# Reordering the four engines' step in a nearest-neighbour attention kernel

## The chip, the cores and the metric

The kernel runs on one core of a Trainium2 chip. The metric is the device time of one execution in microseconds. TensorE (PE in the profile, PEld for its weight loads), VectorE (DVE), ScalarE (ACT), GpSimd (POOL) and SyncE (SP) run side by side and meet through semaphores; DVEq, POOLq and PEq are the queues (sequencers) of an engine.

## The reference

The input `x` is 32 images of 32 channels and 56 x 56 = 3136 points. A first layer adds a convolution whose weights differ at each point. The second layer, where the change lies, is this, for each image:

```python
pts = x.reshape(b, c, n).transpose(0, 2, 1)
p = p / jnp.maximum(jnp.linalg.norm(p, axis=1, keepdims=True), 1e-12)
dist = _pairwise_distance(p)
_, nn_idx = jax.lax.top_k(-dist, K)          # K = 16
nbr = pts[bidx, nn_idx]
...
logits = jax.nn.leaky_relu(cat @ W_att + b_att, negative_slope=0.1)
attn = jax.nn.softmax(logits, axis=2)
agg = jnp.sum(nbr * attn, axis=2)
hfeat = jnp.concatenate([pts, agg], axis=-1)
y = hfeat @ W_conv + b_conv
```

A logit of a pair is a term of the query plus a term of the neighbour, so no gather is needed: the kernel works with a 128 x 3136 matrix of scores and one of masked logits, in which all but the 16 nearest are pushed far down.

## The kernel before

`build` runs six stages one after the other: normalise_input, convolve, prepare, split_halves, attend, normalise_output. The change is in `attend` alone, which begins near 1.43 ms of the trace and ends near 11.46 ms.

`attend` takes 128 query points at a time, a tile: 25 tiles an image, 800 in all (`ALL`). One tile takes these steps, on four engines:

- PE, `score(t, quad)`, twice: four 392-column products (L953, fp32, then L957 with the halved squares) into the four first PSUM banks. Each call waits until ACT has copied the quad before it out of these banks.
- ACT, `copy_scores(t, quad)`, L1066: 128 x 1568 from PSUM to `scores`, of which there are two, by the tile's parity.
- DVE, `search(t, quad)`, L1163: seven MAX8 over 224 columns each; then `top_first` L1232, `drop_first` L1237, `top_second` L1242 find the 16 largest of the 112 candidates; the last one is the 16th score of each query.
- DVE, `lower_bound` L1247 and `set_bound` L1252 make two bounds a little under the 16th; `count_above` L1257 counts, with weights, the candidates at or over the lower one.
- PE, `add_doubts` L964: sums the count over the 128 queries. DVE, `ask_doubts` L1169, turns it into a whole number in SBUF; `settle_doubts` L1174 to L1188 loads it into a register and branches: where it isn't zero, an exact search follows (L1177 to L1184).
- DVE, `bar` L1193: one pass over `scores`, min(score - bound, 0).
- POOL, `clamp(t, k)` L900 and L903: for each half of the columns an elementwise pass that writes `masked`, then a DMA that adds the neighbours' shares. The low half starts after the count of the tile before (`doubt_ready`), the high half after `bar` of the tile before that (`barred`).
- DVE, `mask_low` L1200 and `mask_high` L1207: for each half, masked = -(masked + scores) with its running minimum, one tile behind `search`. ACT, `exponentiate` L1078: exp over 3136 columns, with the sum.
- PE, `turn(t, g)` L978 and L980: transposes `masked` in seven groups (six of four blocks, the last of one) into two PSUM banks in turn; ACT, `copy_turned` L1093, copies each group out.
- PE, `aggregate` L998: 50 products for the weighted sum. PE, `spread_inverse` L988, ACT, `copy_inverse` L1074, and DVE, `invert_total` L1212 and `normalise` L1221, divide by the sum. Every four tiles `convolve_1x1` L1011 and L1012 follows on PE and `copy_y` on ACT; SP loads and stores.

The order on each engine is written by hand in its `body(tile)`; `tile(k)` is the tile k steps back, `tile(-1)` the one to come. Each body is unrolled over 50 tiles (two images) and looped with `Fori` by `each_step`; the first 8 and the last 50 steps are unrolled outside the loop. At the seventh tile of an image SP loads the next image (`next_batch`, 14 DMAs), and `begin_batch` on ACT makes the queries' own terms at an image's first tile.

A wait that stands alone in a queue is written as `gate`:

```python
    engine.wait_ge(sem, value)
    engine.sem_inc(passed, 1)
```

Of the kernel before, what the change touches and what calls it, by code (L numbers as in the profile page):

```python
# [13 lines left out]
N = H * W  # L14
# [3 lines left out]
P = 128  # L18
# [602 lines left out]
NORM_LAG = 5  # L621
# [66 lines left out]
def attend(nc, feat, unit, pieces, share, steep, table, W_emb, b_emb, W_att, b_att, W_conv, b_conv, y):  # L688
# [18 lines left out]
    MARGIN = 1.0e12  # L707
    TINY = 2.0 ** -22
# [4 lines left out]
    with ExitStack() as stack:  # L713
# [16 lines left out]
        low_top = enter(nc.sbuf_tensor("low_top", [P, 2], FP32))  # L730
        best = enter(nc.sbuf_tensor("best", [P, NEIGHBOURS], FP32))
        bound = enter(nc.sbuf_tensor("bound", [P, 2], FP32))
        bound_low = enter(nc.sbuf_tensor("bound_low", [P, 2], FP32))
        over = enter(nc.sbuf_tensor("over", [P, 2], FP32))
        under = enter(nc.sbuf_tensor("under", [P, 2], FP32))
        margin = enter(nc.sbuf_tensor("margin", [P, 2], FP32))
# [37 lines left out]
        low_masked = enter(nc.semaphore("a_low_masked"))  # L774
# [159 lines left out]
        def _(pe):  # L934
# [79 lines left out]
            def body(tile):  # L1014
                here, coming, past, older = tile(0), tile(-1), tile(3), tile(SUM_LAG)
                if older:
                    turn(older, 5)
                if coming:
                    score(coming, 0)
                if older:  # L1020
                    turn(older, 6)
                if past:
                    turn(past, 0)
                    turn(past, 1)
                if tile(Y_LAG) and tile(Y_LAG).ends_group():
                    convolve_1x1(tile(Y_LAG))
                if here:
                    add_doubts(here)
                if past:
                    turn(past, 2)  # L1030
                if older:
                    spread_inverse(older)
                if coming:
                    score(coming, 1)
                if past:
                    turn(past, 3)
                if older:
                    aggregate(older)
                if past:
                    turn(past, 4)  # L1040

# [3 lines left out]
        def _(act):  # L1045
# [3 lines left out]
            def begin_batch(t):  # L1049

                act.wait_ge(bias_ready, 1)
                act.wait_ge(batch_in[t.half], t.pair(16 * LOADS, 16 * LOADS))
                nc.scalar.activation(minus_own[:, t.half, 0:TILES - 1], rows[:, t.half, 0:TILES - 1, C], ACT.Identity,
                                     bias=att_bias[:, 0:1], scale=-1.0).then_inc(own_ready, 1)
                nc.scalar.activation(minus_own[:, t.half, TILES:TILES + 1], rows[:, t.half, TILES:TILES + 1, C], ACT.Identity,
# [397 lines left out]
```

## Time and profile before

| | |
|---|---|
| median of 3 runs | 11595.12 us (11594.07 to 11595.4) |
| the profiled execution | 11598.23 us, its span 11596.5 us |
| `attend` | about 10.0 ms of it, 800 tiles |
| busy share of the span | DVE 82%, PE 77%, ACT 70%, POOL 43% |

The profile is one execution. Its page gives busy time by engine and by group of instructions with what ended the idle time before them; the trace behind it is read as a timeline of a few tiles, as sums over a stretch, and by line. A row of a timeline begins with its start and its duration; "x7" says that seven instructions were merged, and square brackets give the idle time of the engine before it and what ended it. An instruction's own duration and the distance to the next one's start differ, since the ends overlap.

### The profile page before, as it was taken

How to read it: one execution, taken by the hardware profiler on the slowest of the kernel's cores; microseconds unless marked ns; L12 is line 12 of the kernel's file. 1: busy time of each engine (PE TensorE's matmuls, PEld its weight loads, DVE VectorE, ACT ScalarE, POOL GpSimd, SP SyncE). 2: the span in 40 equal slices, each digit the busy share in tenths (PEclk: the TensorE clock that was granted, in tenths of full speed). 3: DMA queues.
4: the chain of work that ended last, by engine and by line, in shares of the span. 5: the costliest groups of instructions: out<-in, count | busy, mean ns of one | idle time of the engine just before them, and what ended most of it. 6: DMA issues, size and time to landing. Idle time of an engine off the chain costs nothing. (4 is left out here: it accounts for less than half of the span.)

```text
span 11596.5 us, 331616 instructions
## 1 busy us (share of the span) xinstructions
PE 8956.0 (77%) x114762; PEld 6411.4 (55%) x114762; DVE 9543.5 (82%) x24722; ACT 8100.1 (70%) x10793; POOL 4929.9 (43%) x3642
## 2 busy tenths in 40 slices
PE   4885578788787888878788887888887878878875
PEld 3664355555555555555555555555555555555553
DVE  1001599999989999999999898989999999989997
ACT  3332377777777777777777777777777777767765
POOL 1221044444444444444444444444444444444442
PEclk9887889999999999999999999999999999989998
DMA  8666867777777777777777777777776777767766
GB/s 203 174 179 173 263 140 153 153 153 151 148 150 150 151 154 148 147 149 152 152 148 154 150 153 145 155 150 151 154 150 140 151 148 146 154 137 156 156 126 208
DMA packets 460414, 1818.08 MB, mean 157 GB/s; under 512 B 166244, under 2 KB 174052, under 8 KB 442084
## 3 DMA queue, kind: packets, MB, share of 16 engines
q0 software_dynamic: 252672, 1380.97, 58.6%
q1 hardware_dynamic: 206020, 414.62, 13.4%
q8 instruction: 1023, 16.76, 0.6%
q14 instruction: 699, 5.73, 0.2%
HBM read 404.97 MB, written 105.90 MB: 44 GB/s over the span
## 5 line engine op out<-in xcount | busy, mean ns | idle before, releaser
L900 POOL TENSOR_SCALAR masked<-steeps,minus_own 128x1568 f32<-128x1568 f32 x1600 | 2498.6, 1562 | 4345.1 <-DVE rest L1257 3622.8
L1163 DVE MAX8 found<-scores 128x8 f32<-128x224 f32 x11200 | 3493.5, 374 | 501.7 <-ACT scores L1066 473.0
L1093 ACT ACTIVATE turned_sb<-psum 128x512 f32<-128x512 f32 (+1 forms) x5600 | 2894.7, 555 | 513.1 <-PE psum L978 419.6
L1066 ACT ACTIVATE scores<-psum 128x1568 f32<-128x1568 f32 x1600 | 2361.6, 1476 | 1098.9 <-PE psum L957 835.8
L980 PE MATMUL psum<-ident_a,masked 128*128 128x128 f32 x19200 | 2719.2, 286 | 72.0 <-issue 67.9
L980 PEld LDWEIGHTS psum<-ident_a,masked 128*128 128x128 f32 x19200 | 2415.2, 197 | 519.3 <-issue 518.2
L903 POOL DMA_DIRECT2D masked<-shares_a x1600 | 2221.1, 1388 | 973.9 <-POOL masked L900 909.8
L978 PE MATMUL psum<-ident_a,masked 128*128 128x128 f32 (+1 forms) x10400 | 1769.3, 285 | 756.0 <-ACT turned_sb L1093 721.7
L1078 ACT ACTIVATE masked<-masked,minus_top 128x3136 f32<-128x3136 f32 x800 | 2337.2, 2922 | 0.0
L978 PEld LDWEIGHTS psum<-ident_a,masked 128*128 128x128 f32 (+1 forms) x10400 | 1107.7, 140 | 1512.5 <-issue 1439.3
L953 PE MATMUL psum<-points 32*128 32x392 f32 x12800 | 1580.4, 564 | 25.9 <-DMA rows<-table 16.7
L1200 DVE CUSTOM_DVE_ANT_0 masked<-masked,scores 128x1568 f32<-128x1568 f32 x800 | 1419.0, 1774 | 196.1 <-DMA masked<-shares_a 195.6
L998 PE MATMUL psum<-turned_sb,rows 128*32 128x128 f32 (+1 forms) x40000 | 1515.3, 280 | 1.1 <-issue 0.6
L1207 DVE CUSTOM_DVE_ANT_0 masked<-masked,scores,low_top 128x1568 f32<-128x1568 f32 x800 | 1480.3, 1850 | 0.2 <-DVE low_top L1200 0.2
L1193 DVE TENSOR_SCALAR scores<-scores,bound 128x3136 f32<-128x3136 f32 x800 | 1463.4, 1829 | 16.7 <-DVEq L1186 12.0
L998 PEld LDWEIGHTS psum<-turned_sb,rows 128*32 128x32 f32 (+1 forms) x40000 | 1135.7, 112 | 270.2 <-issue 178.0
L964 PE MATMUL psum<-ones,above 128*1 128x1 f32 x1600 | 150.8, 163 | 1177.3 <-DVE rest L1257 1174.7
L964 PEld LDWEIGHTS psum<-ones,above 128*1 128x1 f32 x1600 | 86.1, 80 | 1437.5 <-issue 1436.0
L1074 ACT ACTIVATE inverse_sb<-psum 128x128 f32<-128x128 f32 x800 | 222.4, 278 | 876.9 <-PE psum L988 876.5
L339 DVE COPY conv_sb<-conv_ps 128x128 f32 x196 | 57.1, 292 | 894.7 <-PE conv_ps L308 894.7
L327 ACT ACTIVATE w_turned<-w_ps 96x384 f32<-96x384 f32 x784 | 347.8, 486 | 595.1 <-PE w_ps L286 590.8
L953 PEld LDWEIGHTS psum<-points 32*128 32x128 f32 x12800 | 518.1, 189 | 230.7 <-issue 47.3
(148 smaller groups left out, 6610.9 us busy)
## 6 DMA issues: line engine op xcount, KB each, us to landing
masked<-shares_a POOLq DMA_DIRECT2D x1600, 784.0 KB, 7.2
w_in<-in_L_conv_weight_dram POOLq DMA_DIRECT2D x392, 144.0 KB, 3.4
w_in<-in_L_conv_weight_dram SPq DMA_DIRECT2D x392, 144.0 KB, 3.6
points<-unit SPq DMA_DIRECT2D x128, 392.0 KB
shares_a<-share SPq DMA_DIRECT2D x32, 1568.0 KB
steeps<-steep SPq DMA_DIRECT2D x64, 784.0 KB, 6.7
windows<-xg SPq DMA_DIRECT2D x42, 928.0 KB, 14.0
xg<-padded SPq DMA_DIRECT2D x16, 812.0 KB, 18.3
```

The costliest lines, as they stand in the source:

```text
L900: nc.gpsimd.tensor_scalar(masked[:, t.ring, cols], steeps[:, cols], -NEVER, minus_own[:, t.half, at:at + 1], ALU.min, ALU.max).then_inc(cl ...
L903: pool.dma_start(masked[:, t.ring, cols], shares[:, t.half, cols], accum_op=ALU.add).then_inc(slope_in[t.par], 16)
L953: nc.tensor.matmul(ps[:, r * BANK:r * BANK + SCH], points[C * r:C * (r + 1), t.half, t.queries()], points[C * r:C * (r + 1), t.half, at:at ...
L978: last = nc.tensor.transpose(out, block, ident[:])
L980: last = nc.tensor.matmul(out, block, ident[:], start=True, stop=True)
L998: last = nc.tensor.matmul(ps[q:q + C, SUM_BANK:SUM_BANK + P], rows[0:width, t.half, j, 0:C], turned_sb[0:width, t.par, j, :], start=j < PE ...
L1066: nc.scalar.activation(scores[:, t.par, quad * QUAD:(quad + 1) * QUAD].rearrange("p (a b) -> p a b", b=SCH), ps[:, 0:PER * BANK].rearrange ...
L1078: nc.scalar.activation(masked[:, t.ring, :], masked[:, t.ring, :], ACT.Exp, bias=minus_top[:, t.ring:t.ring + 1], scale=-1.0, accum_out=to ...
L1093: nc.scalar.activation(turned_sb[0:high, t.par, g * GROUP:g * GROUP + width // P, :].rearrange("p a b -> p (a b)"), ps[0:high, bank:bank + ...
L1163: n = step(nc.vector.max(found[:, t.par, c, :], scores[:, t.par, c * PART:(c + 1) * PART]))
L1193: nc.vector.tensor_scalar(s, s, bound[:, 0:1], 0.0, ALU.subtract, ALU.min).then_inc(barred, 1)
L1207: nc.vector.tensor_tensor_reduce(m, m, scores[:, t.par, HALF:N], -1.0, low_top[:, t.par:t.par + 1], ALU.add, ALU.min, minus_top[:, t.ring: ...
```

## The change

PE's step before was: turn(s-4, 5), score(s+1, 0), turn(s-4, 6), turn(s-3, 0 and 1), the 1x1 convolution where due, add_doubts(s), turn(s-3, 2), spread_inverse(s-4), score(s+1, 1), turn(s-3, 3), aggregate(s-4), turn(s-3, 4). It becomes: score(s+1, 0), aggregate(s-4), turn(s-3, 4 to 6), turn(s-2, 0 and 1), the 1x1 convolution, score(s+1, 1), add_doubts(s), spread_inverse(s-3), turn(s-2, 2 and 3).

ACT's step becomes: copy_y where due, copy_scores(s+1, 0), copy_turned(s-2, 0 and 1), copy_scores(s+1, 1), copy_inverse(s-3), exponentiate(s-1), copy_turned(s-2, 2 to 6). The queries' own terms are made at the twenty-first tile of the image before (`NEXT_OWN`).

On DVE the two mask halves become one instruction over 3136 columns, behind search(s, 1) as before, so top_first now follows the whole of it. The first quad's copy waits for `masked_ready` (the whole) in place of `low_masked`. Two bound instructions become one; `bar` uses the 16th score itself; normalise and invert_total take tiles one step younger; five of the seven MAX8 of search(s+1, 0), in place of two, stand ahead of ask_doubts, two, in place of five, behind it.

```diff
 # PE
             def body(tile):
-                here, coming, past, older = tile(0), tile(-1), tile(3), tile(SUM_LAG)
-                if older:
-                    turn(older, 5)
+                here, coming, fresh, past, older = tile(0), tile(-1), tile(2), tile(3), tile(SUM_LAG)
                 if coming:
                     score(coming, 0)
...
+                if coming:
+                    score(coming, 1)
                 if here:
                     add_doubts(here)
...
 # ACT
                 if used is not None:
-                    if quad == 0:
-                        act.wait_ge(low_masked, used.count(1, 1))
-                    else:
-                        act.wait_ge(masked_ready, used.count(1, MASKED_FREE + 1))
+                    act.wait_ge(masked_ready, used.count(1, MASKED_FREE + 1))
...
                 if coming:
                     copy_scores(coming, 0, tile(1))
+                if fresh:
+                    copy_turned(fresh, 0, tile(4))
+                    copy_turned(fresh, 1)
+                if coming:
+                    copy_scores(coming, 1, None)
...
                 if tile(1):
                     exponentiate(tile(1))
...
+                if fresh:
+                    for g in range(2, T_GROUPS):
+                        copy_turned(fresh, g)
 # DVE
+                m = masked[:, t.ring, :]
+                nc.vector.tensor_tensor_reduce(m, m, scores[:, t.par, :], -1.0, -NEVER, ALU.add, ALU.min,
+                                               minus_top[:, t.ring:t.ring + 1]).then_inc(masked_ready, 1)
...
-                return step(nc.vector.scalar_tensor_tensor(bound_low[:], over[:], last, margin[:], ALU.mult, ALU.subtract))
-                return step(nc.vector.scalar_tensor_tensor(bound[:], under[:], last, bound_low[:], ALU.mult, ALU.min))
+                return step(nc.vector.tensor_scalar(bound[:], last, MARGIN, None, ALU.subtract))
...
-                nc.vector.tensor_scalar(s, s, bound[:, 0:1], 0.0, ALU.subtract, ALU.min).then_inc(barred, 1)
+                nc.vector.tensor_scalar(s, s, last, 0.0, ALU.subtract, ALU.min).then_inc(barred, 1)
...
                 if coming:
-                    search(coming, 0, 0, 2)
+                    search(coming, 0, 0, 5)
                 if here:
                     ask_doubts(here)
                 if coming:
-                    search(coming, 0, 2)
+                    search(coming, 0, 5)
                 if here:
                     settle_doubts(here)
                     bar(here)
```

`MARGIN` goes from 1.0e12 to 2.0e12 and the relative part of the bound is gone.

## Rows read from the trace of the kernel before

**Rows 1.** The page: busy time, share of the span, instructions of each engine.
```profile
PE 8956.0 (77%) x114762; PEld 6411.4 (55%) x114762; DVE 9543.5 (82%) x24722; ACT 8100.1 (70%) x10793; POOL 4929.9 (43%) x3642
```

**Rows 2.** DVE's groups from 1500 to 11300 us: busy, mean ns, idle before.
```profile
L1193 DVE TENSOR_SCALAR scores<-scores,bound 128x3136 f32<-128x3136 f32 x782 | 1430.3, 1829 | 15.0 <-DVEq L1186 10.4 <-DVE bound L1184 2.1
...
L1200 DVE DVE_READ_ACCUMULATOR2_ANT low_top<- 128x1 f32 x782 | 63.7, 81 | 34.2 <-issue 34.2
...
L1179 DVE MAX8 best<-scores 128x8 f32<-128x3136 f32 x13 | 44.6, 3428 | 0.4
```

**Rows 3.** Timeline, one undisturbed tile: start, us, engine, line [idle before].
```profile
6008.80 2.15 DVE L1163 MAX8 found<-scores 128x8 f32<-128x224 f32 x7
...
6010.87 1.78 DVE L1200 CUSTOM_DVE_ANT_0 masked<-masked,scores 128x1568 f32<-128x1568 f32 x1
...
6012.57 0.28 DVE L1232 MAX8 best<-found 128x8 f32<-128x112 f32 x1
6012.84 1.85 DVE L1207 CUSTOM_DVE_ANT_0 masked<-masked,scores,low_top 128x1568 f32<-128x1568 f32 x1
...
6014.62 0.08 DVE L1207 DVE_READ_ACCUMULATOR2_ANT minus_top<- 128x1 f32 x1
...
6014.88 1.47 ACT L1066 ACTIVATE scores<-psum 128x1568 f32<-128x1568 f32 x1
...
6016.50 0.69 DVE L1163 MAX8 found<-scores 128x8 f32<-128x224 f32 x2 [0.28 <-ACT scores L1066]
...
6017.10 0.13 DVE L1169 TENSOR_SCALAR doubts<-psum 1x1 uint32<-1x1 f32 x1
...
6017.54 0.94 PE L953 MATMUL psum<-points 32*128 32x392 f32 x8
...
6018.58 1.16 PE L980 MATMUL psum<-ident_a,masked 128*128 128x128 f32 x8
...
6018.63 1.82 DVE L1193 TENSOR_SCALAR scores<-scores,bound 128x3136 f32<-128x3136 f32 x1
...
6020.48 2.15 DVE L1163 MAX8 found<-scores 128x8 f32<-128x224 f32 x7
```

**Rows 4.** Timeline, PE, the 1x1 convolution and what follows it.
```profile
6026.76 1.05 PE L1011 MATMUL psum<-agg,y_agg 128*32 128x512 f32 x2
...
6028.71 0.19 PE L964 MATMUL psum<-ones,above 128*1 128x1 f32 x2
```

**Rows 5.** Timeline, a copy of scores that waited for the mask of the low half.
```profile
1638.50 0.08 DVE L1200 DVE_READ_ACCUMULATOR2_ANT low_top<- 128x1 f32 x1
...
1638.67 1.48 ACT L1066 ACTIVATE scores<-psum 128x1568 f32<-128x1568 f32 x1 [10.12 <-DVE low_top L1200]
```

**Rows 6.** Timeline, DVE, the last tile, which has no search behind ask_doubts.
```profile
11453.51 0.14 DVE L1169 TENSOR_SCALAR doubts<-psum 1x1 uint32<-1x1 f32 x1 [0.52 <-PE psum L964]
11454.85 1.85 DVE L1193 TENSOR_SCALAR scores<-scores,bound 128x3136 f32<-128x3136 f32 x1 [1.20 <-DVEq L1186]
```

**Rows 7.** Line 1174, DVE's queue: duration in ns, min/median/max.
```profile
L1174 DVEq TENSOR_LOAD <-doubts x800: 302/305/999, 1445.5 to 11453.8; - x160
```

**Rows 8.** Timeline, PE, score at a lower granted clock, and what follows it.
```profile
1853.12 1.69 PE L953 MATMUL psum<-points 32*128 32x392 f32 x8
...
1855.07 1.22 PE L980 MATMUL psum<-ident_a,masked 128*128 128x128 f32 x4
```

**Rows 9.** Stretches: length; busy of PE, PEld, DVE, ACT, POOL; clock, DMA share, GB/s.
```profile
6000.00:6011.70 11.70, 9.28 (x120) 6.84 (x116) 11.33 (x31) 9.32 (x13) 6.07 (x5) 1.00 0.69 139
...
1852.00:1860.00 8.00, 8.00 (x83) 5.82 (x82) 6.18 (x14) 4.94 (x5) 5.11 (x4) 0.63 0.80 149
```

**Rows 10.** Waits from 1500 to 11300 us: us in total, times, longest.
```profile
DVE masked L1200 <- DMA masked<-shares_a: 186.7, 39, 6.9
```

**Rows 11.** Timeline around the loop's jump back, DVE.
```profile
2170.01 0.08 DVE L1200 DVE_READ_ACCUMULATOR2_ANT low_top<- 128x1 f32 x1 [2.64 <-issue]
...
2178.26 0.69 DVE L1163 MAX8 found<-scores 128x8 f32<-128x224 f32 x2 [4.59 <-ACT scores L1066]
```

More of the change, by code:

```diff
@@ L706, in attend @@
     NEVER = -3.0e38
[L707 to L708 removed]
+    MARGIN = 2.0e12
+    NEXT_OWN = 20
     OWN = TILES
@@ L729, in attend @@
         weight8 = enter(nc.sbuf_tensor("weight8", [P, PARTS, H8], FP32))
-        low_top = enter(nc.sbuf_tensor("low_top", [P, 2], FP32))
         best = enter(nc.sbuf_tensor("best", [P, NEIGHBOURS], FP32))
[L732 to L736, printed above, removed]
+        bound = enter(nc.sbuf_tensor("bound", [P, 1], FP32))
         above = enter(nc.sbuf_tensor("above", [P, 1], FP32))
@@ L1040, in body @@
                     turn(past, 4)
+                    turn(past, 5)
+                    turn(past, 6)
+                if fresh:
+                    turn(fresh, 0)
+                    turn(fresh, 1)
+                if tile(Y_LAG) and tile(Y_LAG).ends_group():
+                    convolve_1x1(tile(Y_LAG))
+                if coming:
+                    score(coming, 1)
+                if here:
+                    add_doubts(here)
+                if past:
+                    spread_inverse(past)
+                if fresh:
+                    turn(fresh, 2)
+                    turn(fresh, 3)
             each_step(pe, body)
@@ L1047, in _, with load_own, first_batch, next_batch @@
             nc.scalar.activation(att_bias[:], ps[:, 0:1], ACT.Copy, scale=-STEEP).then_inc(bias_ready, 1)
[L1049 removed]
+            def load_own(half, loads):
                 act.wait_ge(bias_ready, 1)
[L1052 to L1053 removed]
+                act.wait_ge(batch_in[half], loads)
+                nc.scalar.activation(minus_own[:, half, 0:TILES - 1], rows[:, half, 0:TILES - 1, C], ACT.Identity,
                                      bias=att_bias[:, 0:1], scale=-1.0).then_inc(own_ready, 1)
[L1055 removed]
+                nc.scalar.activation(minus_own[:, half, TILES:TILES + 1], rows[:, half, TILES:TILES + 1, C], ACT.Identity,
                                      bias=att_bias[:, 0:1], scale=-1.0).then_inc(own_ready, 1)
+            def first_batch():
+                load_own(0, 16 * LOADS)
+            def next_batch(t):
+                load_own(1 - t.half, t.pair(16 * LOADS, 16 * LOADS * (1 + t.half)))
             def copy_scores(t, quad, used):
@@ L1135, in _ @@
             nc.vector.memset(weight8[:], 1.0).then_inc(chain, 1)
-            for k in range(2):
-                nc.vector.memset(over[:, k:k + 1], 1.0 + (k + 1) * TINY).then_inc(chain, 1)
-                nc.vector.memset(under[:, k:k + 1], 1.0 - (k + 1) * TINY).then_inc(chain, 1)
-                nc.vector.memset(margin[:, k:k + 1], (k + 1) * MARGIN).then_inc(chain, 1)
             dve.wait_ge(const_loaded, 16 * (6 + PER))
-            dve.wait_ge(chain, 9)
+            dve.wait_ge(chain, 3)
             nc.vector.memset(weight8[:, :, H8 - 1:H8], float(NEIGHBOURS)).then_inc(chain, 1)
             nc.vector.tensor_scalar(spread[:], spread[:], emb_bias[:, 0:1], None, ALU.mult).then_inc(spread_ready, 1)
-            dve.wait_ge(chain, 10)
+            dve.wait_ge(chain, 4)
             dve.sem_clear(chain)
             steps = [0]
+            last = best[:, NEIGHBOURS - 1:NEIGHBOURS]
             def step(instruction):
@@ L1183, in settle_doubts @@
                     nc.vector.tensor_scalar(s, s, -1.0, None, ALU.mult).then_inc(exact, 1)
-                    nc.vector.memset(bound[:], 1.0e38).then_inc(exact, 1)
+                    nc.vector.memset(last, 1.0e38).then_inc(exact, 1)
                 with dve.Else():
```

74 lines of the change are left out of this document (15 added, 59 removed).

## Prediction

> **What bounds the kernel now.** I read the busy shares first, then DVE's groups over the steady stretch, then one tile's timeline, then the waits. DVE is the busiest, 82% [rows 1], and ACT needs 8100.1 / 800 = 10.1 us a tile at most, a bound from above since the other stages are in it. From 1500 to 11300 us there are 782 tiles [rows 2], so 9800 / 782 = 12.53 us each. An undisturbed tile takes 6020.48 - 6008.80 = 11.68 us [rows 3], so 0.85 us a tile, 665 us in all, is disturbance, for which I look further down.
>
> In the undisturbed tile DVE idles once, 0.28 us, for the copy of the first quad [rows 3]. This copy is late because of a loop through two engines, seen by the order in the code: DVE's count releases PE's add_doubts, behind which stand spread_inverse and score(s+1, 1), then ACT's second copy, exp, the rest of the turned groups, and the next tile's first copy, for which DVE waits. DVE and this loop set the pace together.
>
> **Edit 1: PE and ACT reordered.** The second products no longer stand behind the count, so the loop is cut. What is late next is a shorter path. The first quad's copy now waits for the whole mask. Call T the start of the accumulator read behind the mask. ACT starts 1638.67 - 1638.50 = 0.17 after it [rows 5], copies for 1.47 (6014.88 to 6016.35), and MAX8 starts 0.15 after that [rows 3]: S = T + 1.79. I take it that ACT is free at T; its 10.1 us leave some 1.6 us a tile, and its two known waits (0.3 for the second products, 0.7 for the turned groups across two banks, estimates from the 1.04 us of a score and four transposes) fit in. DVE's own small instructions from T to the search take less: 6012.57 to 6012.84 for top_first, and from the end of mask_high to the search 6016.22 - 6014.62 = 1.60 (the wait's 0.28 taken off 6016.50), less 0.26 for a bound instruction, in all 1.61. So DVE waits 0.18 where it waited 0.28.
>
> **Edit 2: one mask.** The low half takes 6012.57 - 6010.87 = 1.70 to the next start, 0.08 less than its own 1.78; the high half 6014.62 - 6012.84 = 1.78 [rows 3]. No row has a mask of 3136 columns. A MAX8 over as many takes 3.43 [rows 2], less the same 0.08 gives 3.35; twice 1.70 less a fixed part saved once, at most 0.14, gives 3.26. I take 3.33, near the MAX8. Gain 3.48 - 3.33 = 0.15, bounds 0.1 and 0.2.
>
> **Edit 3: one bound instruction.** 0.26 us less on DVE, but the search waits for ACT anyway (0.18 before counting a shorter form). Worth nothing by itself, and 0.26 at most were ACT's copy not there. The smaller margin could change how often the exact search runs. It ran 13 times [rows 2]. I worked the scores out again from the inputs: 12 of these tiles have eight or more of the 16 nearest in one part of 224 columns, which no margin changes, and both bounds give the same tiles. So 13 stay.
>
> **Edit 4: five MAX8 ahead of the question, two behind.** This one costs. Behind ask_doubts the queue must see the number, load it, branch and clear a semaphore before bar may start. The last tile shows this path bare: 11454.85 - 11453.51 = 1.34 us [rows 6]. Today five MAX8 hide it: 6018.63 - 6017.10 = 1.53 [rows 3]. With two behind, 0.65 us of work is left to hide 1.34, and bar comes 0.69 later than DVE's work alone would let it. Five MAX8 take 5/7 of 2.07 = 1.48, so bar starts at S + 1.48 + 1.34 = S + 2.82, where it is S + 2.13 now. What is queued behind the wait on DVE is bar, and behind it the next search and mask; POOL's high clamp waits for bar.
> Does the number come in time? Score starts 0.15 after the copy, that is at S; the next instruction on PE starts 1.04 later (6017.54 to 6018.58) and add_doubts takes 0.19 [rows 3, 4], so the number is there at S + 1.27, with 0.2 to spare. The 1x1 convolution now stands ahead of this score; it takes 1.95 [rows 4], but PE has about 2.4 us from the last turned group to the mask's end plus copy, so it is covered; if that cover were gone, it would cost up to 1.95 every fourth tile.
>
> [...]
>
> **Sum.** Bar to search 1.75 (its 1.82 less an overlap as the mask's; the 6020.48 - 6018.63 = 1.85 [rows 3] has 0.1 of waiting for ACT's second copy), seven MAX8 2.07, mask 3.33, T to S 1.79, S to bar 2.82: 11.76 us a tile. An undisturbed tile was 11.68: it gets no shorter. The gain is in the disturbed ones, since PE and ACT now have slack. Over the 782 tiles:
> - 782 x 11.76 = 9196.
> - The mask's wait for the shares while the next image loads stays, 187 [rows 10], plus 13, since 32 times the mask is asked for some 0.4 us sooner after its DMA.
> - DVE's fetch after the loop's jump stays, 34 [rows 2, 11].
> - 13 exact searches: three passes of 3.43, one of 1.83, and 0.3 between, 12.4 each, 161 [rows 2].
> - The loop's jump also stalls PE and ACT; DVE waited 4.59 for a copy [rows 11], 15 times some 69. Between 0 and 69; I take 50, as PE must still fetch.
> - After a stall PE's granted clock is at its lower level (0.63 as a mean, against 1.00) [rows 9], and score then takes 1855.07 - 1853.12 = 1.95 [rows 8]; the number comes 0.7 after the question. 45 stalls (32 loads of an image, 13 exact searches), 30.
> Together 9671 in place of 9800: 129 us less. The queries' own terms, two small instructions of ACT, move away from the image's first tile; only POOL waits for them, and it is busy 43% [rows 1]: nothing. No DMA is moved, and SP's and POOL's queues keep their order. From the profiled execution, 11598.2 - 129 = 11469, and the median lies 3 below it: **11,466 us**, 1.1% less.
>
> **Rivals.**
> [...]
> [...]
> *No change: the exposed branch eats all.* If ACT isn't free at T, by 0.15 us a tile (a turned group late), the pace is 11.92: 11,466 + 125 = 11,591.
> *More.* If the jump costs only DVE's 34 and the clock stays up after stalls, 80 less: 11,386.
>
> **How the numbers follow.** Forecast 0.62 (own range 11,410 to 11,550), more 0.08, no change 0.12, late number 0.13, load's floor 0.02, others slower 0.03 (more exact searches, 12.4 each). The range goes from 11,385 to 11,610 and leaves out the slower cases. About 0.2% (23 us) is what a measurement can tell from no change. Faster 0.71, same 0.12, slower 0.17.
>
> **What would show it.** In the profile after: bar follows the doubts instruction by 1.34 with DVE idle some 0.7 before it, released by its own queue (about 540 us in total); the mask takes about 3.41 and the first MAX8 of a tile comes 1.79 behind its accumulator read; idle before the second quad's search is near zero; undisturbed tiles at 11.76, all alike; 13 exact searches. Wrong would be: bar waiting for PE (late number), the first copy waiting for turned groups rather than the mask, or a wait for the shares that has grown.

## The result: 0.25% slower, and the profile after

The changed kernel takes 11617.74 us (median, 11607.92 to 11632.28), the kernel before beside it on the same chip 11591.2 us. The ratio is 1.0025, 95% interval 1.0016 to 1.0035: some 26 us slower, where 125 us faster was forecast. The profiled execution has a span of 11606.2 us, that of before 11596.5.

First the page of the changed kernel, its busy shares (beside [rows 1]).

```profile
PE 8878.9 (77%) x114762; PEld 6492.5 (56%) x114762; DVE 9232.4 (80%) x22316; ACT 8108.1 (70%) x10793; POOL 4807.2 (41%) x3642
```

DVE has 311 us less to do, and the kernel is no shorter, so DVE must stand idle for as much more. An undisturbed tile on DVE and ACT, by the timeline (beside [rows 3]; the start, the duration, and in brackets the idle time before and its releaser):

```profile
6009.42 0.08 DVE L1187 DVE_READ_ACCUMULATOR2_ANT minus_top<- 128x1 f32 x1
...
6009.54 1.48 ACT L1061 ACTIVATE scores<-psum 128x1568 f32<-128x1568 f32 x1 [1.28 <-DVE minus_top L1187]
...
6010.49 0.15 DVE L1225 TENSOR_SCALAR bound<-best 128x1 f32<-128x1 f32 x1
6010.68 0.34 DVE L1230 SCALAR_TENSOR_TENSOR rest<-found,bound,weight 128x112 f32<-128x112 f32 x1
...
6011.16 1.57 DVE L1150 MAX8 found<-scores 128x8 f32<-128x224 f32 x5
6011.16 0.94 PE L947 MATMUL psum<-points 32*128 32x392 f32 x8 [1.39 <-ACT scores L1061]
...
6012.64 0.13 DVE L1156 TENSOR_SCALAR doubts<-psum 1x1 uint32<-1x1 f32 x1
...
6013.93 1.85 DVE L1180 TENSOR_SCALAR scores<-scores,best 128x3136 f32<-128x3136 f32 x1 [0.57 <-DVEq L1173]
```

From the accumulator read to the first MAX8 it is 6011.16 - 6009.42 = 1.74 us, forecast 1.79. The bare path from the question to bar is 6013.93 - 6012.64 = 1.29, of which 0.57 is idle. The next mask's read comes at 6021.10, so the tile takes 11.68 us, where 11.76 was forecast. The tile of [rows 3] took 11.68 too, but it was no typical one. The next bars of the two kernels, before and after:

```profile
6030.49 1.82 DVE L1193 TENSOR_SCALAR scores<-scores,bound 128x3136 f32<-128x3136 f32 x1
6042.40 1.82 DVE L1193 TENSOR_SCALAR scores<-scores,bound 128x3136 f32<-128x3136 f32 x1
...
6025.63 1.85 DVE L1180 TENSOR_SCALAR scores<-scores,best 128x3136 f32<-128x3136 f32 x1 [0.60 <-DVEq L1173]
```

Before, a tile took 6030.49 - 6018.63 = 11.86 and 6042.40 - 6030.49 = 11.91 us; after, 6025.63 - 6013.93 = 11.70. Over all 800 tiles the distance from one bar to the next has a median of 11.90 us before and 11.71 after; 110 of them lay within 0.05 us of 11.68 before, 426 after. So the plain tile did get shorter, by 0.19 us or some 150 us in all, and the rarer tiles lost it again.

What DVE waited for between 1500 and 11300 us: us in total, times, and the longest. First after:

```profile
DVE scores L1180 <- DVEq L1173: 507.8, 768, 1.7
DVE masked L1187 <- DMA masked<-shares_a: 161.3, 30, 7.1
DVE doubts L1156 <- PE psum L958: 91.5, 170, 1.4
DVE found L1150 <- issue: 71.3, 14, 5.5
DVE agg L1201 <- PE psum L1006: 67.5, 31, 3.3
DVE found L1150 <- ACT scores L1061: 46.7, 56, 3.2
```

and the same view of the kernel before:

```profile
DVE found L1163 <- ACT scores L1066: 445.7, 958, 5.7
DVE masked L1200 <- DMA masked<-shares_a: 186.7, 39, 6.9
DVE low_top L1200 <- issue: 34.2, 14, 2.8
...
DVE scores L1193 <- DVEq L1186: 10.4, 35, 0.4
DVE doubts L1169 <- PE psum L964: 5.1, 20, 0.3
```

The wait for the first copy is gone (445.7 to 46.7), as the reordering promised. In its place stand the bare branch (10.4 to 507.8), the number that comes late (5.1 to 91.5) and the wait of `normalise` for the convolution (none to 67.5). The row of the loop's jump grows too (34.2 to 71.3), but mostly because the stall is counted at another place: the three tiles around a jump took 119.8 us more than three median tiles before, summed over 14 jumps, and 119.2 after. Over the same 9800 us there are 781 tiles in place of 782.

### The profile page after: what moved, and what is told of

It reads as the page before. It is cut to its first block and busy times, and to the rows that moved or that the text cites. A ratio compares the mean times of both kernels' runs of the same rounds, so it can differ in the third digit from the quotient of the medians.

```text
span 11606.2 us, 327612 instructions
## 1 busy us (share of the span) xinstructions
PE 8878.9 (77%) x114762; PEld 6492.5 (56%) x114762; DVE 9232.4 (80%) x22316; ACT 8108.1 (70%) x10793; POOL 4807.2 (41%) x3642
## 5 line engine op out<-in xcount | busy, mean ns | idle before, releaser
L1088 ACT ACTIVATE turned_sb<-psum 128x512 f32<-128x512 f32 (+1 forms) x5600 | 2810.8, 550 | 798.0 <-PE psum L972 495.6
L1187 DVE CUSTOM_DVE_ANT_0 masked<-masked,scores 128x3136 f32<-128x3136 f32 x800 | 2728.6, 3411 | 169.5 <-DMA masked<-shares_a 169.2
L974 PE MATMUL psum<-ident_a,masked 128*128 128x128 f32 x19200 | 2713.4, 287 | 0.1
L947 PE MATMUL psum<-points 32*128 32x392 f32 x12800 | 1611.1, 571 | 1186.3 <-ACT scores L1061 1152.8
L897 POOL DMA_DIRECT2D masked<-shares_a x1600 | 2103.7, 1315 | 974.3 <-POOL masked L894 889.2
L974 PEld LDWEIGHTS psum<-ident_a,masked 128*128 128x128 f32 x19200 | 2465.8, 201 | 42.6 <-issue 0.3
L972 PE MATMUL psum<-ident_a,masked 128*128 128x128 f32 (+1 forms) x10400 | 1782.2, 287 | 881.8 <-ACT turned_sb L1088 879.4
L1180 DVE TENSOR_SCALAR scores<-scores,best 128x3136 f32<-128x3136 f32 x800 | 1484.1, 1855 | 523.0 <-DVEq L1173 520.9
L972 PEld LDWEIGHTS psum<-ident_a,masked 128*128 128x128 f32 (+1 forms) x10400 | 1188.9, 143 | 1237.4 <-issue 1229.3
L992 PE MATMUL psum<-turned_sb,rows 128*32 128x128 f32 (+1 forms) x40000 | 1502.7, 277 | 37.3 <-issue 36.8
L992 PEld LDWEIGHTS psum<-turned_sb,rows 128*32 128x32 f32 (+1 forms) x40000 | 1117.9, 110 | 604.4 <-issue 602.4
L947 PEld LDWEIGHTS psum<-points 32*128 32x128 f32 x12800 | 560.8, 196 | 1557.9 <-issue 1478.9
L951 PE MATMUL psum<-halves_a,minus 3*128 3x392 bf16 x6400 | 593.6, 336 | 0.0
L239 POOL DMA_DIRECT2D w_in<-in_L_conv_weight_dram x392 | 190.3, 490 | 702.3 <-PE w_ps L286 701.3
L308 PE MATMUL conv_ps<-windows,w_turned 96*32 96x32 f32 x18816 | 377.8, 238 | 127.8 <-issue 125.5
L286 PE MATMUL w_ps<-ident_c,w_in 128*96 128x128 f32 x2352 | 396.5, 311 | 92.9 <-DMA w_in<-in_L_conv_weight_dram 64.7
```

What stands on the lines that cost most here:

```text
L897: pool.dma_start(masked[:, t.ring, cols], shares[:, t.half, cols], accum_op=ALU.add).then_inc(slope_in[t.par], 16)
L947: nc.tensor.matmul(ps[:, r * BANK:r * BANK + SCH], points[C * r:C * (r + 1), t.half, t.queries()], points[C * r:C * (r + 1), t.half, at:at ...
L972: last = nc.tensor.transpose(out, block, ident[:])
L974: last = nc.tensor.matmul(out, block, ident[:], start=True, stop=True)
L992: last = nc.tensor.matmul(ps[q:q + C, SUM_BANK:SUM_BANK + P], rows[0:width, t.half, j, 0:C], turned_sb[0:width, t.par, j, :], start=j < PE ...
L1088: nc.scalar.activation(turned_sb[0:high, t.par, g * GROUP:g * GROUP + width // P, :].rearrange("p a b -> p (a b)"), ps[0:high, bank:bank + ...
```

## The experiments

The ratio of each run is to the kernel before on the same chip. These medians of the kernel before lie between 11583 and 11592 us, so a difference between two runs on different chips can be some us off. Beside them I give DVE's waits over the stretch from 1500 to 11300 us; the faster a kernel is, the more tiles lie in it, and in experiments 2, 6, 7, 9 and 10 the end of `attend` too. All but the two that say so (3 and 10) edit the changed kernel. Most edits also moved PE's granted clock: of this stretch 812 us are at its lower level (0.50 of full speed) before, 956 after the change, 683 in experiment 1, 682 in 2, 1242 in 3 and 625 in 10 (sums of the trace's clock records). How much of a run's difference is the clock's was separated in experiments 5 to 7 alone.

**1. Four and three.** The search's MAX8 split 4 and 3 in place of 5 and 2 around the question.

```diff
-                    search(coming, 0, 0, 5)
+                    search(coming, 0, 0, 4)
...
-                    search(coming, 0, 5)
+                    search(coming, 0, 4)
```

> The changed kernel with four MAX8 ahead of ask_doubts and three behind, in place of five and two; nothing else. Theory (the queue's path from the question to the bar, 1.30 us, is bare with two MAX8 behind it): in a tile without the 1x1 convolution the number is there 1.27 us after the first MAX8, so the question moves from 1.48 to 1.27 and the bar with it, and the undisturbed tile goes from 11.68 to 11.47; tiles with the convolution stay, as the number is late in them anyway. Some 600 tiles by 0.2: 120 us less than the changed kernel, 11,500. Rival (the 0.57 us before the bar is the price of the bar's own form, or of a full queue, and not of the path behind the question): the bar stays where it is and the time within 25 us of the changed kernel's 11,618.

11484.4 us, ratio 0.9906 (0.989 to 0.9923): 133 us less than the changed kernel, 0.17 a tile, from one MAX8 moved.

```profile
DVE scores L1180 <- DVEq L1173: 295.9, 778, 1.4
...
DVE doubts L1156 <- PE psum L958: 132.9, 199, 1.6
```

212 us of the branch's idle time go, and 41 of them come back as waiting for the number, which the question now asks for 0.2 us sooner. The bare branch costs about what the forecast said. With the score ahead of the count, a question asked sooner still waits for the number.

**2. The count ahead of the score.** `add_doubts` moved ahead of score(s+1, 1), and the split back at 2 and 5.

```diff
+                if here:
+                    add_doubts(here)
                 if coming:
                     score(coming, 1)
-                if here:
-                    add_doubts(here)
...
+                    search(coming, 0, 0, 2)
...
+                    search(coming, 0, 2)
```

> The changed kernel with add_doubts ahead of score(s+1, 1) on PE, behind the 1x1 convolution as before, and the MAX8 split back at two and five. Theory (the second products ahead of the count are what makes the question late, and the late question is what eats the gain): the number comes about 0.4 us after the first MAX8, the bar 2.13 after it in place of 2.78, an undisturbed tile takes 11.0 to 11.1 in place of 11.68. In convolution tiles the number still waits for the convolution, and ACT's slack (1.28 us a tile) is nearly used up. Between 300 and 450 us less, about 11,250. Rival (the old loop from the count through the second products, ACT's copies and exp comes back, since score waits behind the count again): 11.68 a tile as in the kernel before, 11,590. Second rival (the number is late through PE's clock): question to number over 1 us in most tiles, 11,600.

11373.64 us, ratio 0.9815 (0.9798 to 0.9832): 244 us less than the changed kernel. Its waits:

```profile
DVE found L1150 <- ACT scores L1061: 262.0, 296, 5.8
...
DVE doubts L1156 <- PE psum L958: 145.0, 132, 1.4
DVE agg L1201 <- PE psum L1006: 93.4, 31, 4.7
```

The branch is hidden again (30.3 us in all), and 478 us of idle time with it. By the time of the kernel about half comes back: DVE waits 215 us more for the copy, 54 for the number and 26 for the convolution in `normalise`, which now also waits 57 for `aggregate`. The convolution still stands ahead of the count. Two edits stand in this run, and their shares weren't separated; that the count's place behind the score is what forces the dear split is argued from the order, and from experiment 1.

**3. Five and two in the old order.** The kernel before, with only the split changed.

```diff
-                    search(coming, 0, 0, 2)
+                    search(coming, 0, 0, 5)
...
-                    search(coming, 0, 2)
+                    search(coming, 0, 5)
```

> The kernel before with one edit: five MAX8 ahead of ask_doubts and two behind. Theory (bare path): DVE's part of the pace grows by 0.6 us, the loop through PE and ACT is a chain over two tiles that has DVE's part in it once, so 0.3 a tile: 11.68 becomes about 12.0, and the time 240 us more, 11,835; the bound from above is 0.65 a tile, 12,110. Rival (the split costs nothing; other parts of the change ate the gain): within 25 us of 11,591.

11887.66 us, ratio 1.0257 (1.0239 to 1.0274): 298 us more.

```profile
DVE scores L1193 <- DVEq L1186: 480.5, 752, 1.2
DVE found L1163 <- ACT scores L1066: 306.5, 346, 6.6
```

The price of the branch is nearly that of the changed kernel (0.64 us each, there 0.66), and the wait for the copy gives 139 back. The split is dear in both orders. The 298 us also hold a lower clock (1242 us at the lower level in place of 812), which this run doesn't price apart.

**4. The convolution two groups back.** `Y_LAG` 6 to 5 and `COPY_LAG` 7 to 6, so that `normalise`, which the change made a step younger, no longer meets in its own step the convolution that frees its buffer.

```diff
-Y_LAG = 6
-COPY_LAG = 7
+Y_LAG = 5
+COPY_LAG = 6
```

> The changed kernel with the 1x1 convolution and its copy one step sooner alone (lags 5 and 6 for 6 and 7), its place in PE's step unchanged. Theory: the 31 waits of normalise for the convolution two groups back, 67 us in all, are gone and nothing else: 11,551. Rival (the wait hides behind another one, the clock or the shares): within 20 us of 11,618.

11552.7 us, ratio 0.9967 (0.9956 to 0.9979): 65 us less than the changed kernel. The row of L1201 behind L1006, 67.5 us, is gone from the waits; `normalise` waits 19.7 us for `aggregate` (L992) in its place.

**5. The convolution behind the count as well.** The same, and the convolution behind `spread_inverse`.

```diff
-                if tile(Y_LAG) and tile(Y_LAG).ends_group():
-                    convolve_1x1(tile(Y_LAG))
...
                 if past:
                     spread_inverse(past)
+                if tile(Y_LAG) and tile(Y_LAG).ends_group():
+                    convolve_1x1(tile(Y_LAG))
```

> The changed kernel with the 1x1 convolution behind spread_inverse in place of ahead of score(s+1, 1), and one step sooner, its copy too (lags 5 and 6; behind spread_inverse it can't stay at lag 6, since normalise waits for it in the same step); the question stays at five and two and the count behind the second products. Theory: the 92 us in which the question waited for the number go down to what the lower clock after stalls makes of them, some 25, and the 67 us in which normalise waited for a convolution are gone: 135 us less than the changed kernel, 11,483. Rival (PE's slack is used up by the move, turned groups come late and ACT's first copy with them): not below 11,550.

11821.87 us, ratio 1.0179 (1.014 to 1.0218): the expectation missed by over 300 us, and its rival (not below 11,550) had the direction. The four runs spread from 11744 to 11864 us, and the trace is of the slowest. The number does come in time (26.6 us of waiting), yet the kernel is 269 us slower than experiment 4. A tile with a convolution, by its timeline:

```profile
5957.03 0.19 PE L958 MATMUL psum<-ones,above 128*1 128x1 f32 x2
...
5957.73 1.92 PE L1005 MATMUL psum<-agg,y_agg 128*32 128x512 f32 x2
...
5959.58 1.91 PE L1006 MATMUL psum<-own_feat,y_own 33*32 33x512 f32 x2
...
5962.33 1.91 PE L974 MATMUL psum<-ident_a,masked 128*128 128x128 f32 x8
...
5971.59 1.57 DVE L1150 MAX8 found<-scores 128x8 f32<-128x224 f32 x5 [3.12 <-ACT scores L1061]
```

and the windows of the step before it and of the convolution (busy time by engine, then PE's granted clock, DMA share, GB/s):

```profile
5945.31:5957.73 12.42, 9.74 (x123) 7.25 (x119) 11.64 (x31) 9.85 (x13) 7.04 (x5) 0.98 0.68 135
5957.73:5963.60 5.87, 5.87 (x15) 2.54 (x15) 5.28 (x11) 4.59 (x5) 4.57 (x4) 0.50 0.42 85
```

The granted clock is 0.50 all through the convolution and the two turned groups behind it. These are late, ACT's copies of them are late, and the next tile's first copy, which stands behind, costs DVE 3.12 us. What PE did before the clock fell is in the timeline: it stood idle for 1.44 us (5954.55 to 5955.99) and then worked on a score, the count and the inverse; by the windows the clock is 1.00 up to 5957.34 and 0.50 from there, 0.39 us before the convolution's first product. With the convolution ahead of the score, as in the changed kernel, that idle time is filled. But the tile before has the same idle time, 1.41 us, and the clock behind it is 0.98, so the idle time alone doesn't explain the fall.

Of the 190 full convolutions (512 columns) that another tile follows, 86 ran at the lower level here, and none in experiment 4 or in the changed kernel. Behind those 86 the next tile, from bar to bar, took 16.18 us in the median, behind the others 12.40, where a plain one takes 11.69. That is (16.18 - 12.40) x 86 = 325 us, enough for the whole difference of 269 from experiment 4, of whose tiles those with a convolution took 12.29. From 1500 to 11300 us, 1399 us are at the lower level here, 843 in experiment 4, 956 in the changed kernel and 812 in the kernel before. That the convolution's place costs clock in this order, and that the clock costs the time, is shown; why it falls behind some convolutions and not behind others stays open.

**6. Both: the count ahead and the convolution last.** Experiment 2 with the edits of 5.

> The changed kernel with four edits: add_doubts ahead of score(s+1, 1), the split back at two and five, the 1x1 convolution behind spread_inverse, and the convolution and its copy one step sooner (lags 5 and 6 for 6 and 7). Theory: as count first, and in addition the number is never behind the convolution (92 us of waiting gone) and DVE's normalise doesn't wait for the last convolution of an image (67 us gone). Undisturbed tiles 11.0 to 11.1, about 11,150. Rival (PE has no slack left: the convolution behind the score only moves its 1.95 us onto the turned groups, and through ACT onto the next first copy): no better than count first alone, 11,250, with ACT's first copy of scores waiting for itself and not for the mask.

11307.09 us, ratio 0.9758 (0.9741 to 0.9776), 67 less than experiment 2. The number is waited for once (0.5 us), but ACT's first copy is waited for 443.2 us. Here the clock isn't the reason: with the count ahead of the score, 177 of the 190 full convolutions ran at the upper level though they stand at the same place, and the tile behind them took 12.82 us, where a plain one takes 11.0. The convolution's 2 us on PE's path are enough to make that copy late.

**7. The convolution in two parts.** Experiment 6 (the lines below are against its order on PE; the new functions and ACT's order are left out), with the half of the convolution that reads the tile's own features ahead of the count, where PE is idle anyway, the half that reads `agg` behind `spread_inverse`, and `copy_y` behind the first copy of the scores.

```diff
+                if tile(Y_LAG) and tile(Y_LAG).ends_group():
+                    convolve_own(tile(Y_LAG))
                 if here:
                     add_doubts(here)
                 if coming:
                     score(coming, 1)
                 if past:
                     spread_inverse(past)
                 if tile(Y_LAG) and tile(Y_LAG).ends_group():
-                    convolve_1x1(tile(Y_LAG))
+                    convolve_agg(tile(Y_LAG))
```

> The version with all four edits (11,307), with two more: the convolution's half that needs only the loaded features stands ahead of add_doubts, where PE waits 0.7 us for the count anyway, and the other half behind spread_inverse; ACT's copy of its result stands behind the first copy of scores and not ahead. Theory (in that version convolution tiles are bound by PE's 1.95 and ACT's 0.59 ahead of the first copy, 443 us of DVE's waiting for it): 0.7 + 0.59 less in some 225 tiles where that isn't hidden, half of it in effect: 100 to 200 us less, 11,150. Rival (PE and ACT are bound by the turned groups' banks, not by these): within 40 us of 11,307.

11085.01 us, ratio 0.9567 (0.9551 to 0.9583): 4.3% faster than the kernel before and 222 us faster than experiment 6. The granted clock over the whole span is 0.947, after the change 0.934, and in experiment 6 already 0.948, so these 222 us aren't the clock's. They go with the wait for the first copy, which falls from 443.2 to 156.2 us. Its waits:

```profile
DVE found L1157 <- ACT scores L1068: 156.2, 223, 6.0
...
DVE scores L1187 <- DVEq L1180: 29.4, 71, 1.5
```

and the rows that bound a tile of it, 6014.37 - 6003.27 = 11.10 us:

```profile
6003.27 0.07 DVE L1194 DVE_READ_ACCUMULATOR2_ANT minus_top<- 128x1 f32 x1
...
6005.15 0.19 PE L958 MATMUL psum<-ones,above 128*1 128x1 f32 x2 [0.59 <-DVE rest L1237]
...
6005.66 1.54 DVE L1157 MAX8 found<-scores 128x8 f32<-128x224 f32 x5
...
6007.21 1.85 DVE L1187 TENSOR_SCALAR scores<-scores,best 128x3136 f32<-128x3136 f32 x1
...
6014.37 0.08 DVE L1194 DVE_READ_ACCUMULATOR2_ANT minus_top<- 128x1 f32 x1
```

Bar follows the fifth MAX8 with no idle time in front. This is the change's reordering, with the count back in front and the convolution out of its way.

**8. The mask in halves.** The changed kernel with `mask_low` and `mask_high` as before, `top_first` between them, and the first copy released by the low half.

> The changed kernel with the mask in two halves again, top_first between them, and the first quad's copy waiting for the low half alone; the one bound operation stays. Theory (the whole mask and the single bound operation give nothing, because the first copy then has to wait for the whole mask): from the mask's start to the next search 3.33 + 1.74 = 5.07 with the whole one, 1.70 + 0.27 + 1.78 + 1.33 = 5.08 with halves; the time within 20 us of 11,618. Rival as I had it in the forecast (the one mask gives 0.15 a tile): 120 us more, 11,738.

11463.03 us, ratio 0.9891 (0.9874 to 0.9907): 155 us faster than with the whole mask, where my theory and its rival gave nothing of the kind. The first copy in its timeline, behind the low half:

```profile
6008.92 1.48 ACT L1066 ACTIVATE scores<-psum 128x1568 f32<-128x1568 f32 x1 [1.24 <-DVE low_top L1192]
...
6011.99 1.56 DVE L1155 MAX8 found<-scores 128x8 f32<-128x224 f32 x5
```

From the mask's start (6007.06) to the search it is 4.93 us on DVE's own instructions alone. With the whole mask it is 6011.16 - 6006.09 = 5.07, since the copy can't start before the whole is done. So 0.14 a tile, 110 us, is lost by one mask, not won. Most of the rest is in the late number: 36.8 us in place of 91.5.

**9. Halves with the count first.** Experiments 2 and 7 with the mask in halves.

> What is left of the change when the mask is in halves, add_doubts stands ahead of the second products and the question at two and five: the order of copies and turned groups, the younger lags and the one bound operation. Theory: the order is worth its gain, and the whole mask and the late question took it: 11,374 (count first) less up to 100 for the halves, 11,290. Rival (ACT isn't free at the low half's end at this pace): 11,374.

11386.3 us, ratio 0.9824 (0.9808 to 0.984), 13 over experiment 2. It is also the change with neither the five-and-two split, nor the whole mask, nor the score ahead of the count: what is left of the reordering, with the bound operation, is only 27 us under the bound operation alone (experiment 10 below).

> The version with the convolution in two parts (11,085) with the mask in two halves again. Theory (a whole mask makes the first copy late by what it saves and more, 0.13 a tile at a free ACT): up to 100 us less, 11,000, if ACT is free at the low half's end; at its pace of 11.0 ACT is nearly used up, so I expect some 60, 11,025. Rival (ACT isn't free before the whole mask's end): within 25 us of 11,085.

11105.36 us, ratio 0.9584 (0.9568 to 0.96), 20 over experiment 7. Halves gain nothing in this order, and the intervals of the ratios overlap in both pairs. In the second, DVE waits 73.7 us for the number, where with the whole mask it waits 22.3: it comes to the question sooner and PE doesn't. The price of one mask holds only in the order of the change.

**10. One bound operation in the kernel before.** All of the change's third edit (`bar` on the 16th score too), and nothing else.

```diff
-                    n = lower_bound(n)
                     n = set_bound(n)
...
-                return step(nc.vector.scalar_tensor_tensor(bound[:], under[:], last, bound_low[:], ALU.mult, ALU.min))
+                return step(nc.vector.tensor_scalar(bound[:, 0:1], last, 2.0 * MARGIN, None, ALU.subtract))
```

> The kernel before with the one bound operation alone (and the bar on the 16th score itself). Theory (the old pace is a loop over two tiles through DVE once and through PE and ACT once, and the bound lies on DVE's part ahead of the count): half of 0.26 a tile, 100 us less, 11,488. Rival, as in my forecast (the search waits for ACT anyway, so it is worth nothing): within 25 us of 11,588.

11413.18 us, ratio 0.9846 (0.983 to 0.9862): 179 us less, 0.23 a tile, more than was expected. DVE's path to the search gets shorter by 0.32 us (worked out under 11), yet DVE only waits longer for the copy:

```profile
DVE found L1163 <- ACT scores L1066: 591.0, 900, 8.2
```

So the gain doesn't come from DVE's own path to the search. My reading is that the count behind the bound starts the loop through PE and ACT, and all that stands ahead of the count is on the path of DVE and of the loop alike. The median tile does fall from 11.90 to 11.66 us. This mechanism is argued and not shown, and so is its size: the theory gave some half of it, and the clock rose too (625 us at the lower level in place of 812).

**11. Two bound operations in the changed kernel.**

```diff
+                    n = lower_bound(n)
                     n = set_bound(n)
```

> The changed kernel with the two bound operations of the old one (and bar back on last, as in the change), to price the bound operation in the new order. Theory: in the new order the bound operation stands on DVE's own run between top_second and the count, and nothing hides it, so each of 782 tiles pays about 0.13 us, 100 us in all: 11,717 us, ratio to the kernel before 1.011. Rival: the count is also what releases PE and through it ACT's first copies, as in the old order, and the price is the 179 us that one operation fewer gave there: 11,797 us, ratio 1.018. If the doubt's path (scores to ask) hides it, nothing: 11,618 us.

11662.83 us, ratio 1.007 (1.0053 to 1.0087): 45 us over the changed kernel, or 53 by the two ratios. All three expectations missed. The rows show why: the search starts when the count's read has ended and no longer waits for the copy.

```profile
6009.31 0.22 DVE L1234 SCALAR_TENSOR_TENSOR bound_low<-over,best,margin 128x2 f32<-128x2 f32 x1
...
6009.82 0.33 DVE L1244 SCALAR_TENSOR_TENSOR rest<-found,bound,weight 128x112 f32<-128x112 f32 x1
...
6010.08 1.56 DVE L1159 MAX8 found<-scores 128x8 f32<-128x224 f32 x5
```

The pair takes 6009.82 - 6009.31 = 0.51 to the count, the single operation of the changed kernel 6010.68 - 6010.49 = 0.19: 0.32 more. From the accumulator read (6008.25) the search now starts after 1.83, in the changed kernel after 1.74. So 0.09 is on the path and 0.23 in the shadow of the copy, 70 us in all; 41.6 of it is won back where DVE asks later for a late number (49.9 us in place of 91.5). That makes 28, with 45 to 53 measured; the rest is open. The same edit is thus worth 179 us in the old order and some 50 in the new one.

## Why the prediction was wrong

**What held.** The loop is cut, and ACT is free when the mask ends: it idles 1.28 us there. The first copy sets the search, 1.74 us behind the mask (1.79). The whole mask takes 3.33 from start to read (3.33), which is 3.40 - 3.33 = 0.07 under twice the low half of [rows 3]; the 0.14 that the forecast set as a bound on this part was its estimate. The bare branch is 1.29 (1.34), idle 0.57 a tile (0.69), released by DVE's own queue; experiments 1 and 3 priced it from both sides. 13 exact searches ran. The undisturbed tile is 11.68 (11.76), 0.08 x 782 = 63 us better than forecast.

**The base was misread.** I took one tile of 11.68 for the pace of the kernel before and called the other 665 us disturbance. Its median tile was 11.90, so some 170 of the 665 were the plain tile's, as the loop that edit 1 cuts would explain; "it gets no shorter" was wrong, and an undisturbed tile of 11.76 is itself a gain. The sum doesn't use the 665, so its result doesn't rest on this. But the disturbed tiles, which the forecast took to get cheaper, were in sum some 500 us over the median tile before and 670 after. (The chances also add up to 0.70, 0.12 and 0.18, not 0.71, 0.12 and 0.17.)

**The load's floor.** The forecast gives it 0.02, and no run shows such a term: the register load takes 306 ns in the median of 800 after the change (L1161 on DVE's queue) and 305 before [rows 7], and the bare path with it is 1.29.

**The step that failed: the disturbed tiles.** I had 9671 - 9196 = 475 us in them, and a mean of 12.55 less 11.68 for 781 tiles makes 680. The rows above account for nearly all of it:

| | forecast | after |
|---|---|---|
| exact searches | 161 | 161 (13 of them) |
| wait for the shares | 200 | 161 |
| the number late | 30 | 92 |
| `normalise` behind the convolution | 0 | 68 |
| loop's jump, and copies after stalls | 84 | 71 + 47 |
| branch over 0.57 a tile | 0 | 508 - 768 x 0.57 = 70 |
| sum | 475 | 670 |

(680 - 475) - 63 = 142 us over the forecast; the median came out 152 over it.

- **The number late.** I wrote that PE has about 2.4 us ahead of the score and that the convolution is covered. PE has 1.39, by the bracket on the row of L947 above. I had counted the last turned group as a short one; the odd groups, products with the identity (L974), take 1.06 us where the transposes (L972) take 0.63. That is 0.43 of the 1.0 us that was missing; the prediction doesn't show how it came to 2.4, so the rest stays open. A late tile of the changed kernel, by its timeline:

```profile
5716.86 1.06 PE L974 MATMUL psum<-ident_a,masked 128*128 128x128 f32 x8
5717.85 1.05 PE L1005 MATMUL psum<-agg,y_agg 128*32 128x512 f32 x2
5718.42 1.57 DVE L1150 MAX8 found<-scores 128x8 f32<-128x224 f32 x5
5718.82 1.04 PE L1006 MATMUL psum<-own_feat,y_own 33*32 33x512 f32 x2
5719.80 0.94 PE L947 MATMUL psum<-points 32*128 32x392 f32 x8
5720.84 0.19 PE L958 MATMUL psum<-ones,above 128*1 128x1 f32 x2
5721.07 0.15 DVE L1156 TENSOR_SCALAR doubts<-psum 1x1 uint32<-1x1 f32 x1 [1.08 <-PE psum L958]
```

  The convolution takes 5719.80 - 5717.85 = 1.95 us as forecast. In a tile where PE is on time it pushes the score by 1.95 - 1.39 = 0.56, of which 0.2 is spare; in this one, which follows a score at the lower clock (1.53 us for its first products at 5710.67, in place of 0.94), DVE loses 1.08. I had named the price of lost cover, up to 1.95 every fourth tile, and then given it no chance. Of the 170 waits for the number, 114 have a full convolution in the 6 us before the question, all at the upper clock level, and make 58 us. The other 56 have none there but time at the lower level, and make 33, about what the forecast had for them (30). So the convolution's cover is the term that was missing. The forecast gave 0.13 to a late number, and its sum had 0.7 for one behind a score at the lower clock. At that price it would have taken 129 / 0.7 = 184 tiles to lose the whole gain; 170 lose 0.54 on average, most of them behind the convolution and at the upper clock.
- **`normalise`.** `NORM_LAG` 5 to 4 stands in the diff, and I took a step younger as free. Its `agg` buffer is freed by the convolution of two groups before, which PE reaches later in the same step: 31 waits, 67.5 us. Experiment 4 gave 65 back. A lag that moves has to be followed to who frees the buffer, not only to who fills it.
- **The branch and the queue.** Once the question's path is bare, whatever slows the queue shows too. Once in each turn of the loop bar comes another microsecond late at the same place:

```profile
5186.64 1.85 DVE L1180 TENSOR_SCALAR scores<-scores,best 128x3136 f32<-128x3136 f32 x1 [1.53 <-DVEq L1173]
...
5806.27 1.85 DVE L1180 TENSOR_SCALAR scores<-scores,best 128x3136 f32<-128x3136 f32 x1 [1.49 <-DVEq L1173]
```

  These are 619.6 us apart, one turn of 50 tiles. Before, five MAX8 stood over such places, and bar waited 10.4 us for the queue in all. At the jump itself DVE stood 2.64 us [rows 11] and now

```profile
2169.76 2.15 DVE L1150 MAX8 found<-scores 128x8 f32<-128x224 f32 x7 [5.28 <-issue]
```

  but it then waits less for ACT's copy, and the jump costs the same: from the bar ahead of it to the bar behind it, 2180.39 - 2159.78 = 20.61 us before and 2183.41 - 2162.63 = 20.78 after. So the 71 in the table is no dearer jump; the two rows of its line, 118 us, have to be read together, and the forecast's 84 was too small for them. That the stall is a fetch of instructions, as the forecast has it, no run shows: from 2160 to 2170 us the two instruction queues (q8 and q14) moved 6 packets before and 5 after, where the mean of 10 us is 1.5 in both, but nothing in the traces ties DVE's or PE's idle time to them.

**Edits 2 and 3.** One mask was to gain 0.15 a tile, and costs 0.14 in this order (experiment 8). The DVE time saved was right, and it lay behind the copy, for which it moved the release from the low half to the whole. The bound operation I called worth nothing, since the search waits for ACT anyway. In the new order this is nearly so, some 50 us (experiment 11). In the old order it gave 179 us (experiment 10); the kernel before therefore had a gain in the smallest edit, and the other edits together lost it again. From 11413, the kernel before with that edit, the rest of the change costs 205 us. By means over all tiles of those two traces (experiment 10 and the changed kernel), from the search's start to bar goes from 2.40 to 3.20 us, from the mask to the count from 4.69 to 4.72, from the count to the search from 0.92 to 0.48, and from bar to the mask from 4.29 to 4.14: 0.80 + 0.03 - 0.44 - 0.15 = 0.24 us a tile. The bare branch with the late number (0.80) outweighs what is saved ahead of the search and ahead of the mask (0.59).

**The range** ended at 11,610 and missed the time by 8 us. It was built from the clock and the jump, terms I had seen, and held nothing for the cover of the convolution.

## What to carry to other kernels

An instruction that no other engine waits for can still cost most of its time: 0.32 us less of such work on DVE went with 0.23 a tile in experiment 10. My reading is that it stood ahead of the one that releases another engine's loop, so ask of each edit whom the next release behind it starts. When a step is moved ahead of a count, a flag or a question, price the question's path with all that is now ahead of it, in the tile where the rare work falls and not in the plain one. And when a lag changes by one, follow the buffer to the instruction that frees it. Before one tile is taken for the pace, look at the distribution of all of them; here the sample was 0.22 us under the median. And a wait that grows in one row can be a stall that moved there from another (34.2 to 71.3 us here, with 119.8 and 119.2 across the stalls): compare the time across the stall, not the row.

## What the runs showed of the hardware

- The convolution's products took 1.92 and 1.91 us behind the score, at a granted clock of 0.50 (experiment 5, 5957.73), and 1.05 and 1.04 us ahead of it at 1.00 (the changed kernel, 5717.85), where PE is otherwise idle for 1.39. Behind the score they ran at the lower level in 86 of 190 cases, and the kernel took 269 us more than with them ahead of it, where none did (experiments 5 and 4); at the same place with the count ahead of the score only 13 ran at the lower level (experiment 6).
- Four transposes of 128 x 128 in fp32 took 0.63 us (L972), the same four blocks as products with the identity 1.06 (L974, eight instructions in the trace). A sum over turned groups has to take them apart.
- The two-column bound operations took 0.22 us each and 0.26 to the next start, the one-column `tensor_scalar` 0.15 and 0.19. Of the 0.32 us that one operation fewer saved, 0.26 is one instruction's step and the rest the shorter form.
- One small instruction fewer on DVE and a shorter form of the other, 0.32 us together, gave 179 us in one order of the engines and some 50 in the other.
